# Moving five projection tasks by one or two units in the middle layer of a four-layer graph network

### What is the reference?

```python
def _L1_gnn_ref(seq_inputs, Wq, bq, Wk, bk, Wv, bv, Wf, bf, graph_mask):
    ...
    q = _heads(seq_inputs @ Wq + bq)
    k = _heads(seq_inputs @ Wk + bk)
    v = _heads(seq_inputs @ Wv + bv)
    scores = jnp.einsum('bhqd,bhkd->bhqk', q, k) / np.sqrt(HEAD_SIZE)
    bias = jnp.where(graph_mask, 0.0, NEG)[:, None]
    probs = jax.nn.softmax(scores + bias, axis=-1)
    ctx = jnp.einsum('bhqk,bhkd->bhqd', probs, v)
    ctx = ctx.transpose(0, 2, 1, 3).reshape(seq_inputs.shape[0], seq_inputs.shape[1], H)
    return ctx @ Wf + bf
    ...
    h = jnp.maximum(_layernorm(x, axis=-1), 0.0)
    x = x + _L1_gnn_ref(h, ..., adj)
```

### What was edited?

Two tables change. The second v (task 6) goes from unit 17 to 18, the second q (7) from 18 to 19, the second k (8) from 19 to 21; of the late ones the fourth v (10) goes from unit 0 to 1 and the third q (11) from unit 1 to 2. The operations themselves, and their order among the tasks, stay.

```diff
-TASK_AT = {10: 0, 11: 1, 12: 2, 13: 3, 14: 4, 16: 5, 17: 6, 18: 7, 19: 8, 23: 9}
-LATE_AT = {0: 10, 1: 11, 3: 12}
+TASK_AT = {10: 0, 11: 1, 12: 2, 13: 3, 14: 4, 16: 5, 18: 6, 19: 7, 21: 8, 23: 9}
+LATE_AT = {1: 10, 2: 11, 3: 12}
```

### What did one profiled run look like?

One profiled execution on the slowest core, in us unless ns is written; L12 is line 12 of the kernel. 1 busy time (PEld: TensorE's weight loads), 2 busy tenths in 40 slices (PEclk: granted clock), 3 DMA queues, 4 the chain that ended last, 5 costly groups with the idle time before them and its releaser, 6 DMA issues.

```text
span 3249.6 us, 54278 instructions
## 1 busy us (share of the span) xinstructions
PE 3131.5 (96%) x18528; PEld 1549.3 (48%) x18528; DVE 2650.2 (82%) x5102; ACT 1698.9 (52%) x3155; POOL 1672.4 (51%) x919
## 2 busy tenths in 40 slices
PE   7999999998999999999999699999999999999996
PEld 3444444435555555555555344444444444444442
DVE  5899999997776667666676389999999999999998
ACT  3444454546666666666665345544444445444443
POOL 3566666663333333333333256666666666666665
PEclk9999999999999999999999899999999999999999
DMA  3233323331111010110011323323333333333331
GB/s 126 104 130 130 129 103 128 120 130 43 33 43 56 33 33 33 60 39 33 33 33 40 118 92 121 130 111 123 130 130 128 122 125 129 120 114 129 130 114 69
DMA packets 117813, 304.11 MB, mean 94 GB/s; under 512 B 7008, under 2 KB 91360, under 8 KB 99232
## 3 DMA queue, kind: packets, MB, share of 16 engines
q1 hardware_dynamic: 114464, 296.63, 24.5%
q10 hardware_dynamic: 3200, 5.60, 0.5%
HBM read 250.70 MB, written 51.51 MB: 93 GB/s over the span
## 4 chain that ended last, share of the span: by engine, by line
PE 90%; DVE 4%; ACT 3%; issue 2%; DMA 1%; POOL 0%; SPq 0%; DVEq 0%; ACTq 0%; POOLq 0%
PE bank L526 23%; PE bank L556 15%; PE bank L559 15%; PE bank L664 7%; PE bank L697 5%; PE bank L676 5%; PE bank L685 4%; PE bank L707 4%; PE bank L657 3%; PE bank L581 2%; DVE wts L1124 2%; PE bank L519 2%; PE bank L532 2%; PE bank L536 1%; DVE k_parts L1231 1%
## 5 line engine op out<-in xcount | busy, mean ns | idle before, releaser
L1124 DVE SCALAR_TENSOR_TENSOR wts<-vb,ucol,bank 128x512 f32<-128x512 f32 x2304 | 1528.3, 738 | 109.5 <-PE bank L559 91.7
L526 PE MATMUL bank<-wcat,hnT 128*128 128x384 f32 x2304 | 801.4, 495 | 3.3 <-ACT hnT L789 3.3
L556 PE MATMUL bank<-wts,negm 128*32 128x512 f32 x4608 | 674.6, 597 | 15.3 <-DVE wts L1124 15.2
L559 PE MATMUL bank<-wts,negm 128*3 128x512 f32 x4608 | 669.8, 594 | 0.0
L1453 POOL TENSOR_SCALAR hn<-zb,rinv 128x512 f32<-128x512 f32 x384 | 266.1, 694 | 663.2 <-DVE rinv L1254 366.6
L526 PEld LDWEIGHTS bank<-wcat,hnT 128*128 128x128 f32 x2304 | 421.3, 191 | 369.4 <-issue 85.3
L1377 POOL TENSOR_TENSOR o<-o,rcp 128x1536 f32<-128x1536 f32 x46 | 127.9, 2781 | 485.7 <-ACT o L829 485.7
L1262 DVE COPY wts<-bank 128x512 f32<-128x512 f32 x384 | 260.3, 678 | 134.7 <-PE bank L685 133.6
L983 ACT ACTIVATE zb<-accT,nmax 128x512 f32<-128x512 f32 x384 | 276.2, 719 | 147.6 <-DVE nmax L1246 142.9
L793 ACT ACTIVATE hb<-bank 128x384 f32<-128x384 f32 x192 | 94.4, 491 | 432.3 <-PE bank L526 432.3
L1246 DVE CUSTOM_DVE_ANT_0 accT<-bank,negm 128x512 f32<-128x512 f32 x384 | 263.5, 686 | 57.7 <-PE bank L676 54.3
(11 more groups left out here) (100 smaller groups left out, 4193.8 us busy)
## 6 DMA issues: line engine op xcount, KB each, us to landing
vb<-vd SPq DMA_DIRECT2D x144, 1024.0 KB, 6.3
out<-res SPq DMA_DIRECT2D x64, 768.0 KB, 3.6
xin<-out SPq DMA_DIRECT2D x46, 768.0 KB, 4.5
maskb<-adj_t SPq DMA_DIRECT2D x48, 512.0 KB, 7.0
res<-out SPq DMA_DIRECT2D x16, 768.0 KB, 4.5
xin<-x SPq DMA_DIRECT2D x14, 768.0 KB, 4.5
maskb<-adj SPq DMA_DIRECT2D x16, 256.0 KB, 7.3
wcat<-gat_w ACTq DMA_DIRECT2D x2, 1152.0 KB, 9.1
```

The lines of the kernel that those rows point to most:

```text
L526: last = nc.tensor.matmul(bank[:, 0:D], hnT[:, c, n * P:(n + 1) * P], wcat[:, c, cols], start=c == 0, stop=c == KC - 1)
L556: nc.tensor.matmul(acc[32 * q:32 * q + 32, :], vals[:, s, t, Q * g + q, :], wts[:, v % 2, tt, q, :], start=t == 0, stop=t == NT - 1, tile_ ...
L559: last = nc.tensor.matmul(den[32 * q:32 * q + GROUPS, :], dden[:, s, t, Q * g + q, 2 - g:5 - g], wts[:, v % 2, tt, q, :], start=g == 0 and ...
L1124: last = nc.vector.scalar_tensor_tensor(out=wts[:, v % 2, tt, q, :], in0=vb[:, Q * g + q, :], scalar=ucol[:, s, t, Q * g + q:Q * g + q + 1 ...
```

### How long did it take before?

| what | value |
| --- | --- |
| time, median of 3 runs | 3250.59 us (3248.62 to 3250.94) |
| the profiled execution's own time | 3251.38 us |
| its span | 3249.6 us |
| PE busy | 3131.5 us (96%) |
| DVE busy | 2650.2 us (82%) |
| ACT busy | 1698.9 us (52%) |
| POOL (GpSimd) busy | 1672.4 us (51%) |
| share of PE in the chain that ended last | 90% |
| mean granted clock of TensorE | 0.995 of full speed |

### What happened to the run time?

Run time went up by 0.96%.

The kernel got slower: 3281.39 us median (3280.72 to 3282.46, four runs) against 3250.2 us for the kernel before in the same session (3248.62 to 3250.94), a ratio of 1.0096 with a 95% interval of 1.0081 to 1.0111, or 31.2 us. The profiled span went from 3249.6 to 3279.0 us. The busy time of VectorE (DVE) hardly moved (2650.2 to 2650.4 us), and PE's rose by 6.5 us (3131.5 to 3138.0 us) at the same 18528 instructions; most of the growth is time in which PE waits. TensorE's mean granted clock is 0.995 of full speed in both traces, so the clock is no part of the difference.

What follows compares the result with a forecast made beforehand. PE was taken to bound the middle layer, with a 1.37 us wait per graph (20.6 us over 15). Two waits of about 1.7 us less that give 2.0 us per graph, about 30 us: 3280 us, range 3264 to 3291.

Steps and rivals of the forecast that it cites:

- The wait at the first k changes its name and does not shrink: Middle layer, first k: PE idles 1.6 to 1.7 us before the scores of unit 19, replacing the second v's 1.37 us.
- The second k gets a stop of its own, because its neighbours become those of the first k: Second k at unit 21: scores issued in the next graph's unit 1 wait 1.6 to 1.7 us for unit 0's masking.
- DVE's order makes the wait: First k: unit 17's masking, queued on DVE behind the low part, ends at 1258.85; PE is done at about 1257.2.
- The sum: Graph changes: two waits of about 1.7 us less 1.37 us, 2.0 us for each of 15 graphs, about 30 us.
- The q tasks stay covered: At the q tasks: a long PE task or the product still stands behind them; no added wait was counted.
- The other side, that a later v lets DVE finish in time: Both k's: DVE's masking is ahead of PE, 20.6 us go, 3230 us; faster by over 0.2% given 0.07.

### Why was the prediction right?

A graph of the middle layer is 24 units of scores, softmax and product, and between them stand the projection tasks for the q, k and v of the next graph. TensorE (PE) makes the scores. VectorE (DVE) has two duties here: it masks the scores of a unit, and until that is done PE may not make the scores two units on; and it makes the "low part" of each k, and until that is done the k's bank stays taken. A plain unit is one without a task or product.

The forecast was 3280 us (3264 to 3291), slower by 0.9%; measured were 3281.39 us, slower by 0.96%, 31.2 us. The main cause: at unit 21 the second k no longer has the 3.65 us product with v behind it, so PE runs out of work while DVE makes that k's low part, and the next scores wait for the masking queued behind it: a new stop of 1.80 us in each of 15 graph changes, 27 us. With only the second k's side of the change in place (its move and that of the two late tasks) the kernel took 3279.64 us, 28.7 us more than before; with the two late tasks alone it took 3250.99 us, which is no difference; and with the changed schedule but a low part of 0.57 us in place of 1.50 us, 3254.75 us. The kernel before took 3250.91 us beside these.

Point by point:

- *The wait at the first k changes its name and does not shrink.* Right; it even grew. Before, the second v waited for the k's bank; after, the scores of unit 19 wait for the masking, which stands behind the same low part on DVE's queue. Forecast were 1.6 to 1.7 us of idle. Measured by starts (how much later than without a wait PE's next instructions begin) the stop is 1.80 us, of which 0.10 us is a late group of transposes, against 1.54 us before. The profile's own idle figure is smaller, 1.43 us against 1.37 us before: it counts from the end of the last group's record, and where nothing waits that record runs 0.24 us past the start of the next group. The Trainium skill tells that the recorded end of a TensorE instruction is an estimate and not observed (Perfetto Trace Analysis, section "Tensor Engine Instruction (MATMUL, LD_WEIGHTS)"). No run here shows the true ends, so the sizes go by starts.
- *The second k gets a stop of its own, because its neighbours become those of the first k.* Right, and this is nearly all of the loss: from the transposes to the scores behind them it shows the first k's 2.06 us where 0.36 us is usual, in all 14 graph changes looked at. In the kernel before it had no wait, but only just: the scores started 0.15 us after the masking that they need.
- *DVE's order makes the wait.* Right. With the masking put ahead of the low part and the schedule of the change kept, the scores no longer waited and PE idled 0.78 us before the v behind them instead; the kernel took 3267.48 us, so about half of the loss stays at the v. The Trainium skill states that VectorE's queue is strictly first in, first out (TensorE: Matmul & The Clock Gate, section "Architectural detail: the array is 16× 32×32, not 1× 128×128"). The trace agrees: the masking began 0.04 us after the low part ended, though the scores it masks had been ready for about 4 us (they started at 1221.32 us, 0.71 us long, and their masking at 1226.12 us).
- *The sum.* Forecast was 2 x 1.7 - 1.37 = 2.0 us per graph and 30 us in all. One graph grew from 66.92 to 68.95 us, 2.03 us, which over 15 changes is 30.5 us of the 31.2 us. Both terms were a little low, since the forecast took the new stop from where work would end and the old one from the idle column (1.7 where starts give 1.80, and 1.37 where they give 1.54). That the two errors nearly cancel in the sum is luck; the mechanism is not.
- *The q tasks stay covered* by a long PE task or the product behind them. Right: between 850 and 1780 us PE has no wait after the change but the scores' 28.
- *The other side, that a later v lets DVE finish in time.* It did not come about: moving the v moves the scores of unit 19 ahead of it, and those need DVE just as much.

What stays open is small: the first k's side adds 2.5 us (31.2 - 28.7, from two sessions, and less than their intervals), where the stops' sizes would give 15 x (1.80 - 1.54) = 3.9 us. The traces side with the latter: a graph takes 68.95 us with the whole change and 68.71 us with the second k's side alone, 3.6 us over 15 changes.

### What carries over to other kernels?

When a wait sits on a bank, ask what else its releaser holds up in its own queue: here, taking the waiting instruction further away moved the wait to the next one that needs that engine, and did not shorten it. Before a producer is moved in a hand-made schedule, look at what stands right behind it, since a long independent task there may be the only cover for a slow hand-off. Here distance in units was the wrong measure; what counts is the microseconds of PE work between the k and the scores that need the masking behind its low part. A plain unit, a v and a plain unit give 4.9 us (6.60 us from the start of the k's emptying to those scores, less the 1.70 us lost); with the product in it the stretch gave 6.7 us. Emptying the bank, the exponential, the copy, the low part and the masking take 6.5 us.

### What did the runs show of the hardware that was not expected?

The cut low part was expected to become much shorter, and an eighth of the columns still took 38% of the time: two 64x64 instructions took 0.57 us where two 64x512 took 1.50 us. If the time grows evenly with the columns, these two points give about 0.22 us for each instruction and 1.0 ns per column. The Trainium skill tells of a fixed cost for each VectorE instruction with a source in SBUF (VectorE: DVE Perf Modes, section "The TRN2 errata — SBUF-src ops pay a fixed extra latency per instruction"); the two points fit a fixed cost, though these instructions read a bank as well, and do not show where it comes from.
